# Expert biases added by TensorE from three resident bf16 parts, in place of a broadcast read and two VectorE additions per tile

### What does this kernel compute?

```python
def _L1_ffn_ref(x, gate_w, gate_b, w1, b1, w3, b3, w2, b2, sw1, sb1, sw3, sb3, sw2, sb2):
    ...
    xf = x.reshape(-1, DIM)
    logits = xf @ gate_w + gate_b
    scores = jax.nn.softmax(logits.astype(jnp.float32), axis=-1)
    top_vals, top_idx = jax.lax.top_k(scores, TOPK)
    weights = (top_vals * ROUTE_SCALE).astype(x.dtype)
    cw = (jax.nn.one_hot(top_idx, N_EXPERTS, dtype=x.dtype) * weights[..., None]).sum(axis=1)
    h = jnp.einsum('td,edh->teh', xf, w1) + b1
    g = jnp.einsum('td,edh->teh', xf, w3) + b3
    a = jax.nn.silu(h) * g
    y = jnp.einsum('teh,ehd,te->td', a, w2, cw) + cw @ b2
    z = jax.nn.silu(xf @ sw1 + sb1) * (xf @ sw3 + sb3) @ sw2 + sb2
    return (y + z).reshape(shape)
```

### What does the change do?

At the start, VectorE splits the float32 biases of all experts into three bf16 parts (copy to bf16, subtract, copy the rest, and so on). They go to a DRAM buffer, and before the tiles they are read into SBUF once, with the parts on 3 partitions. In each up product one more matrix product opens the sum in PSUM: three rows of ones times the three parts of that expert's bias. The read of the bias per tile and the two VectorE additions (`hb`, `gb`) are gone, and ScalarE and VectorE read `z1` and `z3` from PSUM themselves. TensorE's waits before it overwrites a PSUM bank move from `hb_ready` and `gb_ready` to `silu_done` and `a_ready`. Three memsets of the second stage stand before the counting instead of after it.

```diff
@@ -64,7 +64,8 @@
 MIDDLE = 14
 REGION = T + 128
 SLOT_ROWS = (E_ - 1) * REGION + (TILES + 1) * 128
-SETUP = 28
+SPLIT = 12 + 5
+SETUP = 28 + 5
 LOOKED_UP = 2 * NT + 7
 RT_STEPS = LOOKED_UP + 7
 
@@ -138,6 +139,7 @@
             return ctx.enter_context(nc.semaphore(name))
 
         token_x = nc.dram_tensor("token_x", [T + 128, D], F32, kind="Internal").ap()
+        bias_parts = nc.dram_tensor("bias_parts", [E_, 3 * 2 * INTER], BF16, kind="Internal").ap()
         slots = nc.dram_tensor("slots", [SLOT_ROWS, 2], F32, kind="Internal").ap()
 
         bank = [ctx.enter_context(nc.psum_tensor(f"bank{i}", [128, 512], F32)) for i in range(8)]
...
@@ -282,6 +284,8 @@
         o1 = big[:, 12:14, :]
         up = big[:, 14:20, :]
         hout = big[0:TT, 8:11, :].rearrange("p a t -> p (a t)")[:, 0:NT * D].rearrange("p (j d) -> p j d", j=NT)
+        b32 = hB[0:E_, :, :].rearrange("e j d -> e (j d)")[:, 0:2 * INTER]
+        parts = big[0:E_, 0:4, :].rearrange("e a t -> e (a t)").bitcast(BF16)[:, 0:6 * INTER].rearrange("e (k n) -> e k n", k=3)
         soft = sb("soft", [128, H * L])
 
         e1 = up[0:SP2, :, :].rearrange("q c t -> q (c t)")[:, 0:2 * H * L].rearrange("q (b h l) -> q b h l", b=2, h=H)
...
@@ -469,6 +475,8 @@
                         for dst, src in first:
                             sp.dma_start(dst, src).then_inc(first_in, 16)
 
+                        sp.wait_ge(made, SPLIT)
+                        sp.dma_start(bias_parts, parts.rearrange("e k n -> e (k n)")).then_inc(parts_out, 16)
                         sp.wait_ge(small_in, 16 * len(small))
                         sp.dma_start(w_qkv[:, :, :], dram["w_qkv"]).then_inc(qkv_in, 16)
                         sp.dma_start(att[:, :, :, :].rearrange("q g m i -> q (g m i)"), dram["att_sums"]).then_inc(qkv_in, 16)
@@ -546,6 +554,7 @@
             def copy(dst, src, sem, **kw):
                 nc.scalar.activation(dst, src, ACT.Identity, **kw).then_inc(sem.sem, 1)
 
+            act.dma_start(b32, dram["b_e"]).then_inc(b_in, 16)
             for dst, src in small:
                 act.dma_start(dst, src).then_inc(small_in, 16)
             act.wait_ge(made, SETUP)
@@ -963,6 +972,13 @@
             step(v.memset(xTA[:, :, :], 0.0))
             for i in range(8):
                 step(v.memset(bank[i][:, :], 0.0))
+            dve.wait_ge(b_in, 16)
+            for k in range(3):
+                step(v.tensor_copy(parts[:, k, :], b32))
+                if k < 2:
+                    step(v.tensor_tensor(b32, b32, parts[:, k, :], ALU.subtract))
+            assert n[0] == SPLIT
+            dve.wait_ge(parts_out, 16)
             dve.wait_ge(small_in, 16 * len(small))
             dve.wait_ge(first_in, 16 * len(first))
 
...
@@ -1288,11 +1304,10 @@
         tile_ = sb("tile_", [1, 3, TILES])
         tilei = sb("tilei", [1, 2, TILES], I32)
         slot = sb("slot", [128, 6, 2])
-        bias = sb("bias", [128, 6, 2 * INTER])
+        bias = sb("bias", [3, E_, 2 * INTER], BF16)
+        ones3 = sb("ones3", [3, 128], BF16)
         xg = sb("xg", [128, 6, D])
         xgT = sb("xgT", [128, RING, DC, 128])
-        hb = sb("hb", [128, RING, INTER])
-        gb = sb("gb", [128, RING, INTER])
         ax = sb("ax", [128, RING, INTER + 1])
         axT = sb("axT", [128, RING, IC, 128])
         yx = sb("yx", [128, RING, D])
@@ -1303,23 +1318,21 @@
         offsets = semaphore("offsets")
         slot_in = [semaphore(f"slot_in{i}") for i in range(6)]
         xg_in = [semaphore(f"xg_in{i}") for i in range(6)]
-        bias_in = [semaphore(f"bias_in{i}") for i in range(6)]
+        bias_in = semaphore("bias_in")
         xg_turned = semaphore("xg_turned")
         pool_passed = semaphore("pool_passed2")
         xgT_ready = semaphore("xgT_ready")
         z1_done = semaphore("z1_done")
         z3_done = semaphore("z3_done")
-        hb_ready = semaphore("hb_ready")
         tanh_done = semaphore("tanh_done")
         silu_done = semaphore("silu_done")
-        gb_ready = semaphore("gb_ready")
         a_ready = semaphore("a_ready")
         a_turned = semaphore("a_turned")
         axT_ready = semaphore("axT_ready")
         y_done = semaphore("y_done")
         y_ready = semaphore("y_ready")
         y_added = semaphore("y_added")
-        PLACED = 14
+        PLACED = 15
 
         class Tile:
 
@@ -1358,6 +1371,7 @@
         @block.sync
         def _(sp):
             sp.dma_start(we[:, MIDDLE:, :], dram["we"][MIDDLE:, :, :].rearrange("e p n -> p e n")).then_inc(we_in, 16)
+            sp.dma_start(bias[:, :, :], bias_parts.rearrange("e (k n) -> k e n", k=3)).then_inc(bias_in, 16)
             sp.wait_ge(placed, PLACED)
 
             def tile(x):
@@ -1366,8 +1380,6 @@
                     sp.wait_ge(y_added, (x.t - 5) * 16)
                 row = sp.value_load(tilei[0:1, 1, x.t:x.t + 1], min_val=0, max_val=SLOT_ROWS - 128)
                 sp.dma_start(slot[:, x.j, :], slots[bass.ds(row, 128), :]).then_inc(slot_in[x.j], 16)
-                e = sp.value_load(tilei[0:1, 0, x.t:x.t + 1], min_val=0, max_val=E_ - 1)
-                sp.dma_start(bias[:, x.j, :], dram["b_e"][bass.ds(e, 1), :].rearrange("a n -> (a n)").partition_broadcast(128)).then_inc(bias_in[x.j], 16)
 
             tiles(sp, tile)
             sp.wait_ge(y_added, 16 * TILES)
@@ -1408,11 +1420,12 @@
         def _(pe):
 
             nc.tensor.matmul(bank[0][0:E_, 0:128], load[:, :], C("ones", TT), start=True, stop=True).then_inc(counted, 1)
-            pe.wait_ge(placed, 3)
+            pe.wait_ge(placed, 7)
 
             nc.tensor.matmul(bank[1][0:TT, 0:E_], padded[:, 0:TT], C("below16", E_), start=True, stop=True).then_inc(offsets, 1)
             pe.wait_ge(placed, PLACED)
             pe.wait_ge(we_in, 16 * 3)
+            pe.wait_ge(bias_in, 16)
 
             last_e = [None]
 
@@ -1432,9 +1445,11 @@
                 last.then_inc(xg_turned, 1)
 
             def up(x, e, a, dst, done):
+                b = 0 if a == 0 else INTER
+                nc.tensor.matmul(dst, ones3[:, :], bias[:, bass.ds(e, 1), b:b + INTER].rearrange("k a n -> k (a n)"), start=True, stop=False)
                 for m in range(DC):
                     last = nc.tensor.matmul(dst, xgT[:, x.k, m, :], weight(e, 128, a + m * INTER, INTER),
-                                            start=m == 0, stop=m == DC - 1)
+                                            start=False, stop=m == DC - 1)
                 last.then_inc(done, 1)
 
             def turn_a(x):
@@ -1461,12 +1476,12 @@
                 e = expert(x.t)
                 pe.wait_ge(xgT_ready, x.t + 1)
                 if x.has(2):
-                    pe.wait_ge(hb_ready, x.t - 1)
+                    pe.wait_ge(silu_done, x.t - 1)
                 up(x, e, 0, z1_bank[x.b], z1_done)
                 if x.before():
                     turn_a(x.before())
                 if x.has(2):
-                    pe.wait_ge(gb_ready, x.t - 1)
+                    pe.wait_ge(a_ready, x.t - 1)
                 up(x, e, W3, z3_bank[x.b], z3_done)
                 if x.after():
                     turn(x.after())
@@ -1495,10 +1510,10 @@
                                      ACT.Identity).then_inc(axT_ready, 1)
 
             def tile(x):
-                act.wait_ge(hb_ready, x.t + 1)
+                act.wait_ge(z1_done, x.t + 1)
                 if x.has(RING):
                     act.wait_ge(a_turned, x.t - RING + 1)
-                nc.scalar.activation(ax[:, x.k, 0:INTER], hb[:, x.k, :], ACT.Tanh, scale=0.5).then_inc(tanh_done, 1)
+                nc.scalar.activation(ax[:, x.k, 0:INTER], z1_bank[x.b], ACT.Tanh, scale=0.5).then_inc(tanh_done, 1)
                 if x.before():
                     turned_a(x.before())
                 if x.after():
@@ -1529,6 +1544,10 @@
                 ins.then_inc(placed, 1)
                 dve.wait_ge(placed, n[0])
 
+            step(v.memset(ax[:, :, INTER:INTER + 1], 2.0))
+            step(v.memset(axT[:, :, :, :], 0.0))
+            step(v.memset(a_bank[:, :], 0.0))
+            step(v.memset(ones3[:, :], 1.0))
             dve.wait_ge(counted, 1)
 
             step(v.tensor_scalar(counti[:, :], bank[0][0:E_, 0:128], 127.0, None, ALU.add))
@@ -1547,23 +1566,15 @@
             step(v.tensor_tensor(tile_[:, 2, :], C("starts", 1), tile_[:, 1, :], ALU.subtract))
             step(v.scalar_tensor_tensor(tilei[:, 1, :], tile_[:, 0, :], float(REGION), tile_[:, 2, :], ALU.mult, ALU.add))
             step(v.tensor_copy(tilei[:, 0, :], tile_[:, 0, :]))
-            step(v.memset(ax[:, :, INTER:INTER + 1], 2.0))
-            step(v.memset(axT[:, :, :, :], 0.0))
-            step(v.memset(a_bank[:, :], 0.0))
             assert n[0] == PLACED
 
             def tile(x):
-                dve.wait_ge(bias_in[x.j], (x.round + 1) * 16)
-                dve.wait_ge(z1_done, x.t + 1)
-                v.tensor_tensor(hb[:, x.k, :], z1_bank[x.b], bias[:, x.j, 0:INTER], ALU.add).then_inc(hb_ready, 1)
                 dve.wait_ge(tanh_done, x.t + 1)
```

(16 more changed lines are left out.)

### Where does the old version spend its time?

The page is one execution under the profiler, slowest core; times in us unless marked ns, Lnnn a source line. Parts: engine busy times, 40 slices in busy tenths (PEclk is TensorE's granted clock), DMA queues, the critical chain, the costliest instruction groups (busy, mean ns, idle before and its releaser), DMA issues. The chain is left out here.

```text
span 1687.2 us, 28424 instructions
## 1 busy us (share of the span) xinstructions
PE 1383.5 (82%) x10717; PEld 994.3 (59%) x10717; DVE 802.7 (48%) x2127; ACT 591.6 (35%) x1269; POOL 438.4 (26%) x314
## 2 busy tenths in 40 slices
PE   2677898998999899899989989996867158777774
PEld 2545676766767676676766667665545035555542
DVE  3242555574574566457357555734433123332331
ACT  1322524542462354346245335522421013222321
POOL 0050420141142224205023320510011024444443
PEclk9788898999999899999989989996987579999998
DMA  7200000010000001000000000000000854444443
GB/s 266 99 22 0 1 22 1 9 29 1 9 8 22 2 9 29 2 8 9 22 8 9 22 1 9 8 1 8 8 1 8 348 171 104 104 104 104 100 98 57
DMA packets 37696, 77.78 MB, mean 46 GB/s; under 512 B 13671, under 2 KB 25031, under 8 KB 34188
## 3 DMA queue, kind: packets, MB, share of 16 engines
q1 hardware_dynamic: 24470, 62.29, 11.6%
q0 software_dynamic: 11328, 13.42, 4.2%
q10 hardware_dynamic: 1766, 0.27, 0.1%
HBM read 64.52 MB, written 12.05 MB: 45 GB/s over the span
## 5 line engine op out<-in xcount | busy, mean ns | idle before, releaser
L547 ACT ACTIVATE we<-bank 128x288 f32<-128x288 f32 (+3 forms) x400 | 182.3, 499 | 254.2 <-PE bank L764 91.3
L695 PE MATMUL bank<-xTB,we 128*128 128x288 f32 x704 | 214.4, 442 | 27.2 <-DVE big L1150 23.3
L527 POOL TENSOR_TENSOR var<-var,const 100x36 f32<-100x36 f32 x32 | 199.8, 6244 | 58.6 <-DVE we L1105 57.9
L695 PEld LDWEIGHTS bank<-xTB,we 128*128 128x128 f32 x704 | 135.0, 205 | 76.7 <-DVE big L1150 24.3
L1436 PE MATMUL bank<-we,xgT 128*128 x408 | 140.5, 468 | 1.2 <-ACT xgT L1488 1.2
L764 PE MATMUL bank<-we 128*128 128x288 f32 x512 | 135.5, 417 | 1.6 <-ACT we L547 1.6
L695 PE MATMUL bank<-big,we 128*128 128x288 f32 x512 | 125.5, 406 | 0.0
L778 PE MATMUL bank<-we 128*101 128x512 f32 x256 | 120.6, 599 | 1.9 <-ACT we L547 1.7
L1558 DVE TENSOR_TENSOR hb<-bank,bias 128x352 f32<-128x352 f32 x51 | 26.7, 524 | 198.2 <-PE bank L1436 198.2
L1392 POOL DMA_INDIRECT out<-yx,slot x51 | 81.3, 1595 | 148.2 <-DMA out<-yx,slot 122.8
L695 PE MATMUL bank<-we 128*128 128x288 f32 x448 | 115.3, 416 | 0.6 <-ACT we L547 0.6
(11 more groups left out here) (166 smaller groups left out, 2235.5 us busy)
## 6 DMA issues: line engine op xcount, KB each, us to landing
bias<-in_b_e SPq DMA_DIRECT2D x51, 352.0 KB, 3.6
we<-in_we SPq DMA_DIRECT2D x1, 11968.0 KB, 32.0
we<-in_patches SPq DMA_DIRECT2D x8, 864.0 KB, 5.7
we<-in_we SPq DMA_DIRECT2D x1, 3264.0 KB, 39.4
we<-in_w_qkv SPq DMA_DIRECT2D x1, 3072.0 KB
token_x<-xB SPq DMA_DIRECT2D x8, 288.0 KB, 2.7
out<-big SPq DMA_DIRECT2D x8, 288.0 KB, 2.6
we<-in_we SPq DMA_DIRECT2D x1, 2176.0 KB, 37.5
```

The costliest lines, as they stand in the source:

```text
L527: nc.gpsimd.tensor_tensor(var[:, 2, :], var[:, 1, :], minus[0:SP2, 0:L], ALU.pow).then_inc(mix_rstd.sem, 1)
L547: nc.scalar.activation(dst, src, ACT.Identity, **kw).then_inc(sem.sem, 1)
L695: last = nc.tensor.matmul(dst, weight[0:n, k, cols], x[0:n, k, :], start=k == 0, stop=k == chunks - 1)
```

### What were the times without the change?

| what | value |
|---|---|
| time, median of 3 runs | 1691.53 us (1688.69 to 1693.9) |
| the profiled execution: its time, its span | 1689.11 us, 1687.2 us |
| mean granted TensorE clock | 0.919 |
| busy: TensorE, VectorE, ScalarE, GpSimd | 82%, 48%, 35%, 26% |
| bias read, per tile | 352 KB, 3.6 us from issue to landing, x51 |
| table read, per tile | 1 KB, 1.7 us, x51 |
| gather, per tile | 3.3 us, x51 |
| indirect add, per tile | 5.2 us, x51 |
| TensorE busy, 1396 to 1500 us | 80.00 of 104 us |

### What was expected?

The serial chain of indirect adds bounds the 51 expert tiles; without the bias read, adds (4.67 us) and TensorE (4.72 us) nearly meet, taken as 4.85 us. 1691.5 - 59 + 4 gives about 1637 us, range 1622 to 1662.

### Did it help?

Run time went down by 2.6%.

| | before | after |
|---|---|---|
| time, median | 1691.71 us | 1648.67 us |
| span of the profiled execution | 1687.2 us | 1643.9 us |
| first add issued, last add issued | 1378.8, 1679.0 us | 1381.2, 1635.9 us |
| per tile, last minus first add over 50 | 6.00 us | 5.09 us |
| TensorE busy, 1450 to 1600 us | 113.11 of 150 us | 150.00 of 150 us |

The ratio is 0.9743 (0.9724 to 0.9762): faster by 43 us, inside the range of 1622 to 1662 us and 11.7 us above the predicted 1637 us. The stretch from the first add to the last is 45.5 us shorter, the first add comes 2.4 us later; that is the whole difference of the spans.

The account below looks back on a forecast made before the run.

Parts of the forecast that it names:

- The read as the brake: Expert tiles: the 352 KB bias read stretches each chained indirect add from 3.8 to over 5 us; the change removes it.
- the strongest rival: Expert tiles: gather and slot read stretch adds, which stay 5.2 us; about 1695 us; within 0.3% 0.04, slower 0.03.
- The VectorE additions bring nothing by themselves: Expert tiles: the two VectorE additions are off the chain of adds, so removing them alone gains nothing.
- A bias product of 0.15 us: TensorE, expert tiles: each bf16 product of 352 columns estimated at 0.15 us, two per tile, 0.30 us together.
- TensorE's own pace of 4.42 us: Expert tiles: before the adds hold it, TensorE starts a tile every 4.42 us; with bias products 4.72 us.
- The sum: Whole kernel: 4.85 us a tile gains 59 us, start costs take 4 back: 1691.5 - 59 + 4, about 1637 us.
- some friction: Expert tiles: allowance taking the tile to 4.85 us, as the limits of 4.67 and 4.72 us nearly meet.
- 3 us at the start: Kernel start: VectorE's splitting fits its 5.34 us wait, but the write to DRAM it then awaits adds about 3 us.
- the 1 us that I had put down for the first tiles: First expert tiles: a cost of about 1 us set against the gain.

### Why the prediction held, and which of its steps failed

- **The read as the brake: right.** I had said that the 352 KB of broadcast bias read per tile stretch each indirect add into the output from 3.8 to over 5 us, and that the chain of adds sets the pace. With the read put back alone the kernel took 1694.92 us, ratio 1.0014 (0.9998 to 1.003) to the kernel before, with adds of 5.2 us; with the read alone taken out of the kernel before, from the seventh tile on, it took 1627.17 us (ratio 0.9605), with adds of 3.8 us. The gather and the table read, which I had named as the strongest rival, ran in both. This is the main cause of the 43 us: a transfer off the chain ran beside the transfer on it and held it up by some 1.4 us each time.
- **The VectorE additions bring nothing by themselves: right for the time.** The kernel before without the read from the seventh tile on, both additions kept (1627.17 us), and the kernel after without its bias products, so with neither (1628.65 us), are 0.1% apart, as the adds set the pace in both.
- **A bias product of 0.15 us: wrong, the term that was mis-sized.** I had scaled the columns of a float32 product. Measured, two products of 3 rows add 0.90 us a tile to TensorE (5.11 against 4.21 us without them), 0.45 us each. Issuing each a second time right behind the first added 5.41 - 5.11 = 0.30 us for two: the columns are 0.15 us each, as estimated. The other 0.30 us per product is paid at each entry from the products of 128 rows: with both products side by side a tile took 4.81 us and the kernel 1634.36 us (ratio to the kernel before 0.9651, against 0.9743 for the change as made). It isn't the change of type, since a product of one float32 row breaks as well (6.17 us a tile, 1705.42 us). It is the few rows: the same bf16 products over 128 rows, of which 125 hold zeros, gave 4.52 us a tile and 1630.53 us (ratio 0.9602). With 3 rows the weight load of the bias product and the first one behind it start only with their own product; with 128 rows they run 0.11 and 0.15 us ahead. The Trainium skill, page "TensorE: Matmul & The Clock Gate", section "Back-to-back issue gap", gives N/2.4 + 2.5 ns at the high clock for an isolated matmul, by which 352 columns would take an estimated 149 ns. The second of two products in a row agrees (0.15 us, granted clock 1.00, which is the 2.4 GHz level). The same page of the Trainium skill, under "The mechanism" of packing small matmuls, says that TensorE pulls a weight load ahead of running products when it goes to other row groups or to the background weight buffer. The trace agrees for loads of 128 rows between products of 128 rows, which ran ahead; those next to a product of 3 rows did not, and there the measurement decides. What in TensorE holds them back stays open.
- **TensorE's own pace of 4.42 us: wrong by 0.21 us, in the other direction.** Without the additions and products TensorE starts a tile every 4.21 us. Before, its down product started only when ScalarE's copy was through, which stood behind a tanh that waited for VectorE's addition. So removing the additions gave TensorE 0.21 us a tile, hidden as long as the adds set the pace.
- **The sum: right in part by luck.** I had put TensorE's own pace, two products and some friction at 4.42 + 0.30 + 0.13 = 4.85 us a tile. TensorE needs 4.21 + 0.30 + 2 x 0.30 = 5.11 us and sets the pace, busy for 150 of 150 us. 5.11 - 4.85 = 0.26 us on 45 intervals is 11.7 us, about the distance from 1637 to 1648.67 us. It is that near because errors offset each other. Had TensorE kept its 4.42 us, a tile would take 4.42 + 0.90 = 5.32 us and the kernel about 1648.67 + 45 x 0.21 = 1658 us, an estimate from these figures and close to 1662 us, the end of the range. And the last tiles, which had no bias read beside their adds before and took (1679.0 - 1660.62)/4 = 4.6 us each, became slower with the change.
- **3 us at the start: not seen.** VectorE's scaling began 0.17 us later (14.29 against 14.12 us): the splitting ended early enough for the write to DRAM to land when the wait for the other loads would have ended anyway. The first add came 2.4 us later, and 1.9 us of these are there already when the first stage issues its last write of the output (1315.4 against 1313.5 us). That is no cost that can be read from one execution: the kernel after and the six kernels made from it for the experiments have the same first stage, and they issue that write between 1313.8 and 1319.0 us. For the 1 us that I had put down for the first tiles no run gives a size either.

### What carries over to other kernels?

A transfer that is not on the critical chain can set the pace if it runs beside a serial chain of transfers; here even one whose data nothing read did so. Compare the chained transfer with and without it in flight, and look for the few iterations at the head or the tail where it is missing. When that brake goes, the next limit is read not from the engine's pace in the old kernel alone, as waits may hide in it. A bias on TensorE as a product over 3 rows cost three times its columns here (0.45 against 0.15 us); zeros up to 128 rows gave back 0.59 us of the 0.60 us a tile beyond the columns, the two small products side by side 0.30 us.

### What did the hardware show beyond what I had expected?

- The weight load of ones took 91 ns over 3 rows and 97 ns over 128 rows in bf16, so the few rows save next to nothing in loading. The Trainium skill, page "TensorE: Matmul & The Clock Gate", section "LDWEIGHTS (loading the stationary operand)", says that the columns set the load time and not the rows. The trace agrees to within 6 ns.
- A product of 3 rows slows its neighbour: the four up instructions behind it take 1.38 us in the chain, 1.18 us behind one of 128 rows.
- The break at a change of rows stood already in the trace of the kernel before, in the shared expert, where products of 64 rows stand between products of 128 rows. Both the loads of 64 rows and the loads of 128 rows behind them start after 0.39 us of idle time that nothing in the profile explains:

```profile
1306.84 0.29 PEld L695 LDWEIGHTS bank<-big,w_sh 64*128 64x128 f32 x2 [0.39 <-issue]
1307.52 2.24 PEld L695 LDWEIGHTS bank<-big,w_sh 128*128 128x128 f32 x10 [0.39 <-issue]
```

  In the down product the last of the three parts has 97 rows, and there is no such break: its 102 loads had 2.6 us of idle time before them in all, and six instructions take 1.30 us in the chain of the kernel after. So 1, 3 and 64 rows broke the stream of 128 rows here, and 97 did not. Read from these rows, the price of the bias products could have been doubted before the run.
- The gathers gained as well, from 3.3 to 2.7 us from issue to landing, without the read beside them.
